# The last score repeated in a second PSUM bank, and picks of 548 columns in one instruction

### What is the reference?

```python
q = jnp.einsum('btd,ed->bte', hidden_states, W_q)
sim = jnp.einsum('pbthn,hkpn->pbthk', q, keys)
scores_xy, idx_xy = jax.lax.top_k(sim, K)
...
all_scores = (sx[..., :, None] + sy[..., None, :]).reshape(b, t, h, K * K)
all_idx = (ix[..., :, None] * nk + iy[..., None, :]).reshape(b, t, h, K * K)
scores, pk = jax.lax.top_k(all_scores, K)
indices = jnp.take_along_axis(all_idx, pk, axis=-1)
de = down_embed[indices]
ue = up_embed[indices]
w = jax.nn.silu(jnp.einsum('btd,bthkd->bthk', hidden_states, de) * jax.nn.softmax(scores, axis=-1))
experts_states = jnp.einsum('bthk,bthkd->btd', w, ue)
dense = jnp.einsum('bti,di->btd', jax.nn.silu(jnp.einsum('btd,id->bti', hidden_states, W_up)), W_down)
return dense + experts_states
```

### What does the change do?

The eight PSUM banks become one tensor, so that a view may run past a bank's end: `scores_of(p)` is the scores' bank and the first 36 columns of the next one. There a new matmul, `last_scores`, writes the last expert's score 36 times. The products of `down` and `add_experts` move to columns 128 to 255 of that bank. `pick` becomes four instructions of 548 columns instead of four of 36 and four of 512. `add_experts` now also waits for the picks of its tile in the following turn, and the first `up` comes behind `last_tokens_t`.

```diff
+        def scores_of(p):
+            return banks[:, (4 * p + 2) * 512:(4 * p + 2) * 512 + WIDE]
+        def results(p):
+            return bank[4 * p + 3][:, P:P + D]
...
-                pe.matmul(bank[4 * p + 2][:, :], xt[p][:, :], down_t[:, :], start=True, stop=True).then_inc(score_mm, 1)
+                pe.matmul(bank[4 * p + 2][:, :], xt[p][:, :], down_t[:, :], start=True, stop=True)
+            def last_scores(p, first=False):
+                pe.matmul(bank[4 * p + 3][:, 0:SUMS], xt[p][:, :], down_t[:, PE_N - 1:PE_N].broadcast_to([P, SUMS]),
+                          start=first, stop=True, skip_group_check=True).then_inc(score_mm, 1)
             def down(i, p):
...
-                pe.wait_ge(x4_ready, 1 + 2 * i - 2 + p + 1 if i is not FIRST else 1)
+                if i is not FIRST:
+                    pe.wait_ge(x4_ready, 1 + 2 * i - 2 + p + 1)
+                else:
+                    pe.wait_ge(picked_ready, 1 + p + 1)
...
-            def add_experts(j, p):
+            def add_experts(j, p, more=True):
                 pe.wait_ge(wt_ready[p], 1 + j + 1)
+                if more:
+                    pe.wait_ge(picked_ready, 1 + 2 * j + 2 + p + 1)
...
                     down(i, p)
                     if more:
                         scores(i + 1, p)
+                        last_scores(p)
                         up(i + 1, p)
...
             for p in two:
                 scores(FIRST, p)
-            for p in two:
-                up(FIRST, p)
             last_tokens_t(NB - 1)
             pe.wait_ge(xt3_ready, NB)
+            for p in two:
+                last_scores(p, first=True)
+                up(FIRST, p)
...
-                for lo, hi, scores in ((DENSE, WIDE, got[:, PE_N - 1:PE_N].broadcast_to([P, SUMS])), (0, DENSE, got[:, :])):
-                    for h in range(HP):
-                        ins = dve.scalar_tensor_tensor(out=picked[p][:, h, lo:hi], in0=vv[p][:, h, lo:hi],
-                                                       scalar=best[p][:, h, TOP - 1:TOP], in1=scores,
-                                                       op0=ALU.is_ge, op1=ALU.mult)
+                for h in range(HP):
+                    ins = dve.scalar_tensor_tensor(out=picked[p][:, h, :], in0=vv[p][:, h, 0:WIDE],
+                                                   scalar=best[p][:, h, TOP - 1:TOP], in1=scores_of(p),
+                                                   op0=ALU.is_ge, op1=ALU.mult)
```

More of the change, by code:

```diff
@@ L86, in sem @@
             return ctx.enter_context(nc.semaphore(name))
-        bank = [ctx.enter_context(nc.psum_tensor(f"bank{n}", [P, 512], F32)) for n in range(8)]
+        banks = ctx.enter_context(nc.psum_tensor("banks", [P, 8 * 512], F32))
+        bank = [banks[:, n * 512:(n + 1) * 512] for n in range(8)]
         two = range(2)
@@ L1048, in scores @@
                 pe.wait_ge(picked_ready, 1 + 2 * i - 2 + p + 1 if i is not FIRST else 1)
-                pe.matmul(bank[4 * p + 2][:, :], xt[p][:, :], down_t[:, :], start=True, stop=True).then_inc(score_mm, 1)
+                pe.matmul(bank[4 * p + 2][:, :], xt[p][:, :], down_t[:, :], start=True, stop=True)
+            def last_scores(p, first=False):
+                pe.matmul(bank[4 * p + 3][:, 0:SUMS], xt[p][:, :], down_t[:, PE_N - 1:PE_N].broadcast_to([P, SUMS]),
+                          start=first, stop=True, skip_group_check=True).then_inc(score_mm, 1)
             def down(i, p):
                 pe.wait_ge(h1_ready, 1 + 2 * i + p + 1)
-                pe.wait_ge(x4_ready, 1 + 2 * i - 2 + p + 1 if i is not FIRST else 1)
+                if i is not FIRST:
+                    pe.wait_ge(x4_ready, 1 + 2 * i - 2 + p + 1)
+                else:
+                    pe.wait_ge(picked_ready, 1 + p + 1)
                 for c in range(FC):
-                    pe.matmul(bank[4 * p + 3][:, 0:D], h1[p][:, c, :], w_down_t[:, c, :], start=c == 0, stop=False)
+                    pe.matmul(results(p), h1[p][:, c, :], w_down_t[:, c, :], start=c == 0, stop=False)
             def back(j, p, more=True):
@@ L1066, in back @@
                 ins.then_inc(wt_mm, 1)
-            def add_experts(j, p):
+            def add_experts(j, p, more=True):
                 pe.wait_ge(wt_ready[p], 1 + j + 1)
+                if more:
+                    pe.wait_ge(picked_ready, 1 + 2 * j + 2 + p + 1)
                 for c in range(FC):
-                    ins = pe.matmul(bank[4 * p + 3][:, 0:D], w_t[p][:, c, :], up_e[:, c, :], start=False, stop=c == FC - 1)
+                    ins = pe.matmul(results(p), w_t[p][:, c, :], up_e[:, c, :], start=False, stop=c == FC - 1)
                 ins.then_inc(out_mm, 1)
@@ L1112, in _ @@
             for p in two:
-                add_experts(NT // 2 - 1, p)
+                add_experts(NT // 2 - 1, p, more=False)
         @block.vector
@@ L1423, in pick @@
             def pick(i, p):
-                got = bank[4 * p + 2]
                 dve.wait_ge(best_ready, 1 + 2 * i + p + 1)
@@ L1450, in result @@
                 xs = x_all[:, bass.ds(2 * j + p, 1), :].rearrange("p o d -> p (o d)")
-                dve.tensor_tensor(xs, xs, bank[4 * p + 3][:, 0:D], ALU.add).then_inc(x4_ready, 1)
+                dve.tensor_tensor(xs, xs, results(p), ALU.add).then_inc(x4_ready, 1)
             def turn(i, j, more):
```

### What does the profiler show before the change?

How to read it: one execution, slowest core, us unless ns; L and a number is a source line. 1 busy time by engine, 2 the same in 40 slices (tenths; PEclk the granted TensorE clock), 3 DMA queues, 4 the chain that set the end, 5 groups by cost and what they waited for, 6 DMA issues and landing times.

```text
span 527.0 us, 9355 instructions
## 1 busy us (share of the span) xinstructions
PE 414.0 (79%) x2528; PEld 343.7 (65%) x2528; DVE 376.8 (71%) x1597; ACT 348.8 (66%) x652; POOL 345.6 (66%) x254
## 2 busy tenths in 40 slices
PE   3978898819999828776759888787888877879866
PEld 2767786508998717765448666675767755668656
DVE  3457778502322227986899999999999999999991
ACT  1362745412222206997788989889898898888994
POOL 5236777750000075650599888988889888898884
PEclk9596969778999955777989889999889999998898
DMA  6982000013677111110000000000000000000000
GB/s 198 336 216 75 21 30 21 31 62 88 194 225 214 55 45 35 53 39 2 10 11 11 20 10 20 20 10 20 10 20 20 10 19 10 20 20 11 18 1 21
DMA packets 42417, 29.70 MB, mean 56 GB/s; under 512 B 4155, under 2 KB 38555, under 8 KB 42395
## 3 DMA queue, kind: packets, MB, share of 16 engines
q1 hardware_dynamic: 38539, 22.85, 15.2%
q0 software_dynamic: 2624, 6.30, 3.6%
q10 hardware_dynamic: 1232, 0.31, 0.3%
HBM read 18.95 MB, written 8.39 MB: 52 GB/s over the span
## 4 chain that ended last, share of the span: by engine, by line
PE 23%; DVE 15%; ACT 7%; issue 6%; POOL 3%; ACTq 0%; DVEq 0%; POOLq 0%
DVE picked_sb L1432 12%; ACT arena_sb L728 5%; PE bank L1055 5%; PE bank L1043 5%; PE bank L1049 5%; PE bank L1064 3%; PE bank L1038 3%; POOL arena_sb L485 3%; PE bank L1071 2%; DVE arena_sb L1445 1%; ACT xh_sb L518 0%; PE bank L1109 0%; DVE x_all_sb L1451 0%; DVE cbn_sb L1313 0%; PE bank L1011 0%
## 5 line engine op out<-in xcount | busy, mean ns | idle before, releaser
L485 POOL TENSOR_TENSOR arena_sb<-arena_sb,picked_sb 128x2192 f32<-128x2192 f32 x31 | 149.9, 4856 | 22.4 <-DVE picked_sb L1432 19.9
L1432 DVE SCALAR_TENSOR_TENSOR picked_sb<-arena_sb,best_sb,bank 128x36 f32<-128x36 f32 (+1 forms) x256 | 107.8, 494 | 1.2
L1064 PE MATMUL bank<-ident_sb,arena_sb 128*128 128x128 f32 x496 | 69.6, 301 | 33.4 <-DVE arena_sb L1445 31.1
L477 POOL TENSOR_TENSOR arena_sb<-near_sb,sim_y_sb 128x1536 f32<-128x1536 f32 x32 | 87.9, 2770 | 0.9 <-DVE near_sb L1396 0.9
L1064 PEld LDWEIGHTS bank<-ident_sb,arena_sb 128*128 128x128 f32 x496 | 64.4, 167 | 36.7 <-issue 29.9
L728 ACT ACTIVATE arena_sb<-arena_sb,bsum_sb 128x548 f32<-128x548 f32 x124 | 82.9, 740 | 5.4 <-POOL arena_sb L485 5.4
L450 POOL DMA_INDIRECT picked_sb<-made,made_row_sb x32 | 30.9, 966 | 79.0 <-DMA made<-arena_sb 70.1
L722 ACT ACTIVATE arena_sb<-arena_sb 128x2192 f32<-128x2192 f32 x32 | 65.3, 2040 | 0.2
L1055 PE MATMUL bank<-w_down_t_sb,h_sb 128*128 128x128 f32 x256 | 34.7, 279 | 13.3 <-DVE x_all_sb L1451 12.4
L1043 PEld LDWEIGHTS bank<-xt_sb,w_up_t_sb 128*128 128x128 f32 x256 | 33.5, 192 | 14.8 <-issue 14.8
L1055 PEld LDWEIGHTS bank<-w_down_t_sb,h_sb 128*128 128x128 f32 x256 | 31.1, 191 | 16.2 <-issue 16.2
(11 more groups left out here) (179 smaller groups left out, 875.7 us busy)
## 6 DMA issues: line engine op xcount, KB each, us to landing
w_sb<-w SPq DMA_DIRECT2D x32, 256.0 KB, 3.3
x_all_sb<-x SPq DMA_DIRECT2D x8, 256.0 KB, 3.4
slots<-arena_sb POOLq DMA_DIRECT2D x4, 512.0 KB, 8.5
arena_sb<-slots SPq DMA_DIRECT2D x16, 128.0 KB, 3.1
made<-arena_sb SPq DMA_DIRECT2D x16, 128.0 KB, 1.9
xt_sb<-x_t_sb SPq DMA_DIRECT2D x32, 64.0 KB, 1.8
out<-x_all_sb SPq DMA_DIRECT2D x32, 64.0 KB, 1.5
ctx_t_sb<-ctx_t SPq DMA_DIRECT2D x8, 154.0 KB, 4.0
```

Of the source, the lines that this page charges most:

```text
L477: pool.tensor_tensor(vv[p][:, 0:HP - 1, 0:DENSE].rearrange("p h (i j) -> p h i j", i=XI), near[p][:, 0:HP - 1, TOP:2 * TOP].unsqueeze(3).b ...
L485: pool.tensor_tensor(pp[p][:, :, :], pp[p][:, :, :], picked[p][:, :, :], ALU.mult).then_inc(weighed, 1)
L1064: ins = pe.matmul(bank[4 * p][0:n, c * P:(c + 1) * P], pp[p][:, h, c * P:c * P + n], ident[:, :], is_transpose=True, start=h == 0, stop=h ...
L1432: ins = dve.scalar_tensor_tensor(out=picked[p][:, h, lo:hi], in0=vv[p][:, h, lo:hi], scalar=best[p][:, h, TOP - 1:TOP], in1=scores, op0=AL ...
```

### How long did it take before?

| what | before |
|---|---|
| median of three runs | 528.96 us |
| the profiled execution: its time, its span | 529.23 us, 527.0 us |
| PE busy | 414.0 us (79%) |
| DVE busy | 376.8 us (71%) |
| ACT busy | 348.8 us (66%) |
| POOL busy | 345.6 us (66%) |
| last stage's turn, 410.60 to 427.07 us: PE, DVE, ACT, POOL busy | 12.99, 15.34, 14.67, 15.11 us |

### Did it help?

The kernel now needs 1.4% more time.

The changed kernel takes 538.3 us (median of nine runs, 534.4 to 539.0) against 529.9 us (median of ten, 528.8 to 531.7). The ratio is 1.0139, 95% interval 1.0114 to 1.0164: slower by about 7.4 us (the medians lie 8.4 us apart). The forecast was slower, 532.5 us, with a range to 537. Executions more than 1.5% above the fastest of the same kernel are left out of all times here: one of the changed kernel, 542.5 us, and two of the kernel with the new wait alone, 547.9 and 549.2 us.

What follows compares the result with a forecast made beforehand. The chain from the second tile's picks over TensorE to ScalarE's silus bounds the 16.45 us turn. -1.0 + 0.8 + 0.5 = +0.3 us a turn, about 4 us over 14 turns: 532.5 us, range 525 to 537.

Steps and rivals of the forecast that it cites:

- the new wait: Before `add_experts` of the second tile: 1.0 us of matmuls after the picks replace `result`'s 0.35, 0.7 to 0.8 us more a turn.
- the chain: Last stage: second tile's picks on DVE, TensorE's down, scores, up, then ScalarE set the turn, some 0.3 us over GpSimd.
- shorter picks: VectorE's picks in each tile: four of 548 columns take 2.9 us instead of 3.37, saving 1.0 us a turn.
- the small matmuls: TensorE, between scores and up: one a tile, two passes of about 0.12 us each, adding 0.5 us a turn.
- 0.5 saved a tile, 1.0 a turn, all on the chain: VectorE's picks of both tiles: each tile's 0.5 us saving was counted as shortening the turn, 1.0 us together.
- The way out that the prediction named: Last stage: small matmuls hide, picks shrink 0.65 us a tile, GpSimd sets the turn, about 523 us; any faster result 0.22.

### Why was the prediction right in direction and too small in size?

The kernel became about 1.4% slower (ratio 1.0139; medians 529.9 and 538.3 us) because the change puts more on the chain that sets each of 14 turns of the last stage than it takes off: a turn went from 16.46 to 17.07 us, by 0.61, where the forecast had 0.3 (-1.0 for shorter picks, +0.8 for the new wait, +0.5 for the small matmuls) and 532.5 us. The main cause is the new wait, by which TensorE may start the second tile's `add_experts` only when VectorE's picks of that tile in the next turn have ended. With that wait alone added to the kernel before, the turn grew to 17.15 us and the kernel took 538 us against 530.5.

- **The chain was named rightly.** The prediction held that the second tile's picks, then `down`, scores and `up` on TensorE, then `hidden` and the silus on ScalarE set the turn, and not GpSimd. After the change ScalarE waits for `hidden` 31.2 us in 14 turns, instead of 14.3 us.
- **The new wait was sized rightly**: 0.7 to 0.8 us a turn forecast, 0.77 us between the second picks' end and `down` in the two traces, 0.69 us in the turn when added alone. The Trainium skill, page "PSUM — Partial Sum Buffer", section Terms, says that TensorE's writing and VectorE's reading of one bank at the same time collide. That is a reason for such a wait once the picks read the results' bank; no run here shows such a collision.
- **The small matmuls were sized about rightly**: 0.5 us a turn forecast; 0.38 us between the starts of `down` and `hidden` in the two traces, 0.44 us in the turn when they were added alone. They stand between scores and `up` and are not hidden.
- **The picks shrank as forecast**: 3.38 to 2.87 us a tile, by 0.5 us. The Trainium skill, page "VectorE: DVE Perf Modes", section "The TRN2 errata — SBUF-src ops pay a fixed extra latency per instruction", gives a VectorE instruction from PSUM to SBUF 120 cycles beside one cycle per column without a perf mode, which at its 0.96 GHz would by estimate be 0.70 us for 548 columns. As a spacing the trace agrees: four such picks take 2.87 us and one lasts 0.78, so they start 0.70 us apart; the recorded duration of one is longer than the estimate.
- **The step that failed was "0.5 saved a tile, 1.0 a turn, all on the chain".** Only the second tile's 0.5 us a turn was gained. The term took it that whatever shortens the first tile's picks brings the second tile's forward. But between the two VectorE has `norms` of the first tile (a sum and a reciprocal), which needs ScalarE's exponentials of `best`, and ScalarE issues those behind a table load (1.28 us) and the large exponentials of the first tile (2.03 us). Before, they started at 410.17 us in the turn read, took 0.33 us for both tiles, and the first picks ended at 410.55: both ended together, and VectorE showed no wait in any of the 14 turns. Only once, in the first turn of the stage, did it show one, of 0.38 us at 262.91 us. With picks 0.5 us shorter VectorE waits about 0.38 us for the exponentials in every turn, and the second picks start 3.72 us after the first instead of 3.76. With the wide picks alone, without wait and matmuls, the spacing was 3.73 us and the turn 15.99 us on the mean, 0.47 less. With the small exponentials moved ahead in the changed kernel the spacing fell to 3.26 us, the turn to 16.60 us and the time to 530.9 us, a ratio of 1.0018 instead of 1.0139; the same move in the kernel before changed nothing (1.000, 0.998 to 1.002).

That the direction came out as forecast owes something to this error. With both savings on the chain, as the forecast had them, the turn measured 16.60 us, only 0.14 more than before, and the time is not to be told from the kernel before (1.0018, 0.9992 to 1.0044).

The parts measured one by one nearly add up: +0.69 for the wait, +0.44 for the small matmuls and -0.47 for the picks make +0.66 us a turn, against +0.61 measured. The forecast's own terms with only the lost half of the saving put right, -0.5 + 0.8 + 0.5, give +0.8 us a turn; that is a little too much, as the wait and the small matmuls measured 0.69 and 0.44 in the turn.

Fourteen turns at +0.61 us are 8.5 us. The two profiled executions differ by less, 6.9 us: the changed kernel's entered the 14 turns 0.35 us later, but behind them it took 19.3 us to the end and the other 21.3. There the last two sets of transposes before the final `add_experts` ran at a mean granted clock of 0.68 before (3.09 and 2.50 us) and at full clock, 1.00, after (1.97 and 1.92 us). Why the clock differed there is open; the medians, 8.4 us apart, do not rest on that one execution.

The way out that the prediction named (small matmuls hidden, GpSimd setting the turn, 523 us) did not come about: in the changed kernel GpSimd waited 26.2 us in the 14 turns, for ScalarE's exponentials.

### What carries over to other kernels?

A saving counts only as far as the next instruction on the same engine can use it: before crediting a shorter instruction, look up when the inputs of its successor arrive, even where the trace shows no wait; an input that arrives just as the instruction before ends shows none. An instruction merged on one engine may need data in a place that a second engine writes; the wait that keeps them apart is then part of the price, and here (0.7 us a turn) it exceeded what the merge gained (0.47). Take a wait's cost from what it delays on the chain, not from the idle time it shows: TensorE's 1.73 us before `add_experts` had replaced an idle time of 1.57 us before `down`. That idle time itself stood in only seven of the 14 turns before, and all 14 were 16.45 to 16.46 us long.

### What did the runs show of the hardware that was not expected?

A fp32 matmul of 36 columns is not cheap by its columns: the trace shows it as two matmuls, which took 0.31 us from start to end, and each lengthened the run from `down` to `hidden` by 0.19 us in the changed kernel (5.56 to 5.94 us for two) and by 0.23 us when they were added alone (6.02 us), while the two matmuls of the 512-column scores took 1.02 us from start to end. A wide VectorE instruction that reads across the end of a PSUM bank shows no extra cost: four picks over two banks took 2.87 us, and four that read one repeated column of a single bank took 2.87 us as well.
